# Cross attention: which engine issues the split queries' transfers to DRAM, and where in its order

## The edit

SP waits for the split queries and issues the two query writes itself, behind its six loads of the first key half and ahead of its wait for these writes. ScalarE's function `spread_queries`, with its wait and its two DMA instructions, goes, in the steps of cross attention and at the end of self attention, where it served batch 0.

```diff
@@ -373,6 +373,10 @@
                 for k, (_, kp) in enumerate(TERMS):
                     sp.dma_start(kst[b.u][k * HD:(k + 1) * HD, 0:H // 2],
                                  k_spread[b.u, kp].rearrange("(d h) k -> d h k", h=H)[:, 0:H // 2]).then_inc(st_a[b.u], 16)
+                sp.wait_ge(q_split, b.n + 1)
+                for c in range(DC):
+                    sp.dma_start(q_spread[:, c * P:c * P + P, :].rearrange("t p s -> p t s"), qparts[:, :, c, :]
+                                 ).then_inc(q_out[c], 16)
                 for c in range(DC):
                     sp.wait_ge(q_out[c], (b.n + 1) * 16)
                 for k, (qp, _) in enumerate(TERMS):
@@ -658,7 +662,6 @@
                 copy_pT(b, 3)
                 if last:
                     copy_oT(b)
-                    spread_queries(x0)
 
 
 
@@ -673,12 +676,6 @@
                 act.wait_ge(m_turned, b.n * NHG + a + 1)
                 act.copy(qst[b.u][STACK:FULL, a * HPG:(a + 1) * HPG, :],
                          max_bank().unsqueeze(1).broadcast_to([MROWS, HPG, S])).then_inc(m_ready, 1)
-
-            def spread_queries(b):
-                act.wait_ge(q_split, b.n + 1)
-                for c in range(DC):
-                    act.dma_start(q_spread[:, c * P:c * P + P, :].rearrange("t p s -> p t s"), qparts[:, :, c, :]
-                                  ).then_inc(q_out[c], 16)
 
             def xcopy_hsT(b, first=False):
                 act.wait_ge(x_hs_turned[b.u], b.i + 1)
@@ -721,8 +718,6 @@
                             xcopy_hsT(b.next())
                         if n == 3:
                             xcopy_k(b.next(), 1, False)
-                        if n == 7:
-                            spread_queries(b.next())
                     if place != FIRST:
                         if n == 12:
                             xcopy_oT(b.prev())
```

## The computation

```python
q = (query @ Wq + bq).reshape(B, Nq, 16, 16).transpose(0, 2, 1, 3)   # B=16, Nq=112
k = (key @ Wk + bk).reshape(B, Nk, 16, 16).transpose(0, 2, 1, 3)     # Nk=375
v = (value @ Wv + bv).reshape(B, Nk, 16, 16).transpose(0, 2, 1, 3)
attn = softmax(einsum('bhqd,bhkd->bhqk', q, k) * SCALE, axis=-1)
out = einsum('bhqk,bhkd->bhqd', attn, v)
return out.transpose(0, 2, 1, 3).reshape(B, Nq, 256) @ Wo + bo
```

## The kernel as it stood

| | before |
|---|---|
| median of 3 runs | 1074.45 us (1074.32 to 1077.95) |
| profiled execution, its own time | 1072.37 us |
| its span in the profile | 1070.5 us |
| TensorE matmul busy | 888.2 us (83%) |
| VectorE busy | 549.9 us (51%) |
| ScalarE busy | 418.9 us (39%) |
| GpSimd busy | 361.8 us (34%) |
| query writes (`q_spread<-big`, ScalarE's queue) | 32 |
| query loads (`big<-q_spread`, SP's queue) | 96 |

### One profiled run, no edit

One profiled execution on the slowest core, in us unless ns is written; L12 is line 12 of the kernel. 1 busy time (PEld: TensorE's weight loads), 2 busy tenths in 40 slices (PEclk: granted clock), 3 DMA queues, 4 the chain that ended last, 5 costly groups with the idle time before them and its releaser, 6 DMA issues.

```text
span 1070.5 us, 22945 instructions
## 1 busy us (share of the span) xinstructions
PE 888.2 (83%) x6858; PEld 650.7 (61%) x6859; DVE 549.9 (51%) x1759; ACT 418.9 (39%) x988; POOL 361.8 (34%) x491
## 2 busy tenths in 40 slices
PE   0789999999866998889988898670099999999996
PEld 0667777777544666666666666470056766767764
DVE  3347877777826567677676777351022222222221
ACT  1725555545512454555545555320022322223221
POOL 3743443443423244222442232115512232232232
PEclk9999999999966899999999999755599999999998
DMA  9600000000034345555456653398334444444442
GB/s 216 193 1 3 0 0 0 0 0 0 11 85 96 96 107 118 126 120 102 105 118 124 123 97 85 98 372 292 98 92 119 108 120 115 108 127 109 108 127 49
DMA packets 84864, 106.19 MB, mean 99 GB/s; under 512 B 28584, under 2 KB 72136, under 8 KB 84808
## 3 DMA queue, kind: packets, MB, share of 16 engines
q1 hardware_dynamic: 65456, 94.75, 33.2%
q0 software_dynamic: 6576, 8.29, 4.9%
q10 hardware_dynamic: 12800, 2.75, 1.2%
HBM read 78.78 MB, written 26.98 MB: 99 GB/s over the span
## 4 chain that ended last, share of the span: by engine, by line
PE 53%; issue 13%; POOL 12%; DVE 10%; ACT 7%; ACTq 1%; DMA 1%; DVEq 1%; POOLq 1%; SPq 0%
PE banks L1132 12%; PE banks L1151 11%; PE banks L799 4%; POOL big L516 3%; POOL big L518 3%; PE banks L961 3%; PE banks L1143 3%; PE banks L834 3%; POOL slots L568 3%; ACT big L618 3%; PE banks L951 2%; POOL big L520 2%; PE banks L846 2%; DVE big L1274 2%; PE banks L1006 2%
## 5 line engine op out<-in xcount | busy, mean ns | idle before, releaser
L1388 DVE TENSOR_REDUCE big<-banks 112x1 f32<-112x375 f32 x256 | 134.8, 542 | 81.1 <-PE banks L974 80.4
L668 ACT ACTIVATE big<-banks 125x336 f32<-125x336 f32 x256 | 110.4, 453 | 83.2 <-PE banks L994 68.1
L1132 PE MATMUL banks<-big,xT 128*128 x280 | 128.9, 604 | 1.1 <-DVE xT L1557 0.6
L1151 PE MATMUL banks<-big,work 128*128 x560 | 126.8, 379 | 0.8 <-ACT work L757 0.8
L752 ACT ACTIVATE work<-work 128x512 f32<-128x512 f32 x70 | 43.0, 630 | 197.7 <-DVE work L1565 197.7
L1565 DVE TENSOR_TENSOR work<-banks,work 128x512 f32<-128x512 f32 x70 | 45.3, 687 | 142.7 <-DMA work<-in_b 132.2
L1151 PEld LDWEIGHTS banks<-big,work 128*128 128x128 f32 x560 | 103.7, 190 | 13.7 <-issue 1.1
L994 PEld LDWEIGHTS banks<-big,work 108*125 108x125 bf16 x768 | 83.2, 141 | 41.5 <-ACT big L668 27.5
L516 POOL TENSOR_TENSOR big<-big 128x375 f32<-128x375 f32 (+1 forms) x48 | 38.7, 806 | 205.9 <-ACT big L696 205.0
L974 PE MATMUL banks<-work,big 96*112 96x375 bf16 x256 | 89.2, 349 | 22.4 <-DVE big L1388 13.4
L994 PE MATMUL banks<-big,work 108*125 108x112 bf16 x768 | 87.8, 224 | 20.5 <-ACT big L668 20.3
(11 more groups left out here) (170 smaller groups left out, 1553.5 us busy)
## 6 DMA issues: line engine op xcount, KB each, us to landing
work<-in_b SPq DMA_DIRECT2D x35, 640.0 KB, 3.8
work<-k_spread SPq DMA_DIRECT2D x192, 93.8 KB, 3.2
big<-in_w SPq DMA_DIRECT2D x16, 1024.0 KB, 12.8
k_spread<-big SPq DMA_DIRECT2D x32, 281.2 KB, 3.2
big<-q_spread SPq DMA_DIRECT2D x96, 56.0 KB, 2.8
slots<-fill SPq DMA_DIRECT2D x1, 4644.0 KB, 17.6
xt<-slots SPq DMA_DIRECT2D x36, 128.0 KB, 2.0
big<-in_ctxT SPq DMA_DIRECT2D x16, 281.2 KB, 3.6
```

The lines of the kernel that those rows point to most:

```text
L668: act.activation(xprobT[n % 8][:], bank[2 + n % 2][0:KBS, 0:KB * S], ACT.Exp, scale=SCALE).then_inc(xexp_done, 1)
L1132: m = pe.matmul(bank[2 + k][:, :], xT[j.u][:, c, :], w1[:, at(e), c, k * HALF:(k + 1) * HALF].rearrange("p e f -> p (e f)"), start=(c == 0 ...
L1151: m = pe.matmul(bank[6 + j.u][:, 0:D], hidT[j.u][:, f, :], w2[:, at(e), f, :].rearrange("p e d -> p (e d)"), start=(f == 0), stop=(f == FC ...
L1388: dve.tensor_reduce(nmax_x[:, n:n + 1], bank[n % 2][0:S, 0:KV], AX.X, ALU.max, negate=True).then_inc(xmax_done, 1)
```

## Timing with the edit

Change in run time: +2.9%.

| | before | after |
|---|---|---|
| median, beside each other | 1075.49 us (1074.32 to 1077.95) | 1116.14 us (1099.76 to 1698.06), 4 runs |
| median, once more on one chip | 1074.62 us (1072.55 to 1080.36) | 1114.09 us (1112.24 to 1116.39) |
| profiled execution / its span | 1072.37 / 1070.5 us | 1114.09 / 1112.2 us |
| mean granted TensorE clock | 0.927 | 0.885 |
| TensorE matmul busy | 888.2 us | 922.1 us |

The change makes the kernel slower: the ratio after to before was 1.0289, with an interval of 1.0171 to 1.0408, and 1.0348 (1.0307 to 1.0389) in the second measurement. The ratios go by the fast runs alone, those within 1.5% of a kernel's fastest: in the first measurement 1114.09 and 1099.76 us, without 1118.19 and 1698.06 us.

What follows compares the result with a forecast made beforehand. The prediction took TensorE's wait for late query loads in cross attention as the bound: about 1.5 us for each of 15 batches, about +21 us, giving 1095 us, range 1080 to 1110.

Steps and rivals of the forecast that it cites:

- The chain: Cross attention: SP issues the query writes 4.3 us later, so query loads come 1.4 to 2.3 us late every batch.
- The chain's terms: SP's queue: writes land in 3.0 to 3.3 us, query loads issue over 2.67 us and land in 2.3 to 3.1 us.
- VectorE's cleared backlog: Cross attention: VectorE catches up during TensorE's wait for the query loads, which may give 0.3 us back per batch.
- The regained stall: Cross attention, ScalarE's step 7: its 2.31 us idle goes; the 1.07 us TensorE regains only lengthens its wait for query loads.
- The step that failed: the clock: Cross attention, TensorE: no term for late loads slowing the clock; about 1.5 us a batch, less where the clock is low.
- The sum: Cross attention: about 1.5 us for each of 15 batches, less where the clock is low, about +21 us in all.
- The other side: Cross attention: writes and loads land in time, 15 times 1.07 us comes back, about 1058 us; chance of faster 0.08.

## Looking back

### Why the prediction was right in direction and too low in size

**Main cause.** SP's queue runs in order, and behind the six key loads the query writes leave about 4 us later than ScalarE issued them; their 3.2 us to landing then stand between key loads and query loads, where they had been hidden beside the key loads. TensorE's first score product of a batch waits for the loads, 33.9 us in cross attention instead of 7.9. That costs twice: by the wait itself, and by TensorE's clock, which fell to half behind five of these waits and stayed there for 10 to 31 us. With TensorE given useless products through part of each wait, and no transfer moved, the kernel took 1093.32 us instead of 1114.09: 20.8 of the 39.5 us lost (1114.09 less 1074.62) came back with the clock kept up (a mean granted clock of 0.92 to 0.93 instead of 0.88 to 0.89), and 18.7 us remain, mostly for the late loads as far as is known. The batches of the profile give a split of their own: 1.1 us for each of 13 batches and 1.1 us for the first make 15.4 us, and the rest of 41.5 us, some 26 us, lies almost all in the six batches at a lower clock. By either count the clock took more than half.

**The chain: right.** The prediction had the query loads landing 1.4 to 2.3 us after TensorE wants them, every batch anew. The batches at full clock took mostly 23.2 us instead of 22.16. The delay came back in most batches, but not in all: behind some of the batches at a low clock the wait was 0.27 or 0.49 us or none. That the moment of the writes does it, and not the engine that issues, was shown both ways: with SP issuing the same writes ahead of the key loads the kernel took 1065.25 us, and with ScalarE issuing them at its step 12 instead of 7 it took 1105.72 us. The Trainium skill says in "DMA: Bandwidth & Descriptors", section "Issuing engines are not separate DMA queues", that DMAs started by different engines run on the same 16 DMA engines, and that starting them from several engines at once saves only the time that an engine needs to start them. The runs agree as far as times show it: with the writes early, SP instead of ScalarE as the issuer gave 9.4 us (1074.62 to 1065.25), by taking 0.92 us of issuing a batch and the wait before it off ScalarE; how much either gave was not tried.

**The chain's terms: a little off.** The write's landing was taken as 3.0 to 3.3 us and is 3.2. The query load's was taken as 2.3 to 3.1 us, the upper end from loads queued right behind key loads and the lower from no row; here, behind a wait that emptied the queue, it is 2.1 us. The 0.3 us credited for VectorE's cleared backlog, which no row showed either, came only as 0.07 us in the batch shown: from a batch's first score product to its key loads it was 12.49 us before (495.05 less 482.56) and 12.42 us after (511.17 less 498.75). Together they made the delay 1.1 us a batch against 1.5 us forecast.

**The regained stall: right.** The prediction had ScalarE's stop behind the split, and the 1.07 us of TensorE that hang on it, going and only lengthening the wait at the batch's end. They went: TensorE's waits for ScalarE's exponentials in cross attention fell from 20.3 to 0.3 us, and in the batch shown idle time moved from the middle of the batch to one gap of 2.06 us at its border.

**The step that failed: the clock.** The sum took TensorE's clock as it was before, with its low stretch at the start of cross attention as a small discount; that the late loads would themselves slow TensorE stood at nothing. Six of the 13 later batches fell to a mean granted clock of 0.60 to 0.85 and took 26.4 to 28.7 us, 31.5 us more than the same number of batches before. Two misses ran against each other: the late loads cost some 15 us instead of the 21 us forecast, and the clock, with no term of its own, cost 20.8 to 26 us more. So +21 us were forecast and 39.5 us measured, and the medians, 1116 and 1114 us, lie above the range's end at 1110 us; the first measurement's ratio alone (1.0289, about 1107 us) lies inside it, with one of its two runs at 1099.76 us and a granted clock of 0.907 instead of 0.885. The Trainium skill describes such a pattern in "TensorE: Matmul & The Clock Gate", section "HAM oscillation — how this bites in real kernels": a wait for a DMA in each round of a loop puts the clock back, and the next round starts slow. The trace agrees in kind, though not in every round: the granted clock went from 1.00 to 0.50 right behind a wait of 2.06 us, and so behind four others of 2.08 to 2.23 us, but not behind two of 2.00 and 2.06 us.

**The other side.** The prediction's strongest case against itself, writes and loads landing in time with the stall's time won back (1058 us), did not happen here, as the loads' chain was 3.5 us longer (6.24 us from the key loads' start to the query loads' start instead of 2.74). It is near what the same writes ahead of the key loads gave: 1065.25 us, ratio 0.9897 (0.9835 to 0.9959).

### What to carry to other kernels

Where an engine issues its DMAs in order, put a write that a later load must wait for ahead of the independent transfers, so that its latency runs beside them; here who issued it was worth 9.4 us with the writes early, and when they were issued 31 to 49 us. When a change moves scattered short idle times of TensorE into one wait at a border, cut the trace by batch and read the granted clock of each stretch before pricing the wait by its length alone. A loss to the clock can be told from the loss to the wait, roughly, by giving TensorE useless work in the wait; the work's own cost stays in the remainder.

### What the hardware showed beyond what was expected

The granted clock fell from 1.00 to 0.50 behind a TensorE wait of 2.06 us and stayed there for some 30 us (from about 522.5 to 553), through slices in which TensorE was busy from end to end in all but one. Behind four other waits, of 2.08 to 2.23 us, it was at half for 10 to 14 us. It did not fall behind every such wait: behind one of 2.06 us (at 448.19) and one of 2.00 us (at 578.04) it stayed at 1.00. And it fell for some 3 us at about 441, where TensorE's longest idle time just before was 0.59 us. What decides between these was not tried.
